# Both feed-forward stages of a hybrid layer in four units of 256 tokens in place of two of 512

### What does this kernel compute?

```python
# x: (16, 512, 128); D = 128, H = 16 heads of HD = 8, L = 64, E = 8 experts
def ffn(x, gamma1, Wq, bq, Wdown, bdown, Wup, bup, Wo, bo, gamma2, Wg, bg, We):
    h = rmsnorm(x, gamma1)
    q = (h @ Wq + bq).reshape(b, t, H, HD)
    kv = ((h @ Wdown + bdown) @ Wup + bup).reshape(b, t, H, 2 * HD)
    k, v = jnp.split(kv, 2, axis=-1)
    att = jnp.einsum('bthd,btgd->bthg', q, k) / np.sqrt(HD)
    att = jax.nn.softmax(att, axis=-1)
    out = jnp.einsum('bthg,btgd->bthd', att, v).reshape(b, t, D)
    x = x + (out @ Wo + bo)
    h2 = rmsnorm(x, gamma2)
    gate = jax.nn.softmax(h2 @ Wg + bg, axis=-1)
    return x + jnp.einsum('btd,edf,bte->btf', h2, We, gate)

x = x + state_space(layernorm(x))
x = x + ffn(layernorm(x))
x = x + recurrence(layernorm(x))
x = x + ffn(layernorm(x))
```

### What was edited?

A unit is now half a batch: `UT` = 2 blocks of 128 tokens, `UP` = 256 tokens, `UNITS` = 4 units per core, so there are six rounds. Tiles that held four blocks now hold two, and operations over a whole unit are half as wide. The pieces for blocks 2 and 3 are gone from every body, and the scores of both blocks of a unit are begun in its `pre` round. The total work in tokens is as before; the operations that are issued once per unit are issued twice as often.

```diff
+    UT, UNITS, UP = NT // 2, 2 * B, NT // 2 * P
...
+        def unit(x, n):
+
+            at = n.index() % 2 * UT
+            return x[:, n.index() // 2, at:at + UT, :]
...
@@ gpsimd
-                if mid:
-                    values(mid, 2)
...
-                    pool.tensor_tensor(xr[:, :, :], x1[:, :, :], x_in[:, post.index(), :, :], ALU.add).then_inc(xr_ready, 1)
-                if mid:
-                    values(mid, 3)
-
-            pipelined(pool, body)
+                    pool.tensor_tensor(xr[:, :, :], x1[:, :, :], unit(x_in, post), ALU.add).then_inc(xr_ready, 1)
+
+            pipelined(pool, body, UNITS)
@@ scalar
                 if post:
                     mixture(post, 0)
-                if mid:
-                    exponentials(mid, 3)
+                if pre:
+
+                    act.wait_ge(kv_ps, pre.count())
+                    for a, dst in enumerate((kk[:, :, :], v[:, pre.slot, :, :])):
+                        act.activation(dst, ps[:, KV0, :].rearrange("p (m a x) -> p m a x", a=2, x=DM)[:, :, a, :],
+                                       ACT.Copy).then_inc(qkv_ready, 1)
                 if post:
                     mixture(post, 1)
...
-                if post:
-                    mixture(post, 2)
-                    mixture(post, 3)
@@ vector
                     less_maximum(mid, 0)
                     less_maximum(mid, 1)
-                    scores(mid, 2)
                 if post:
                     attended(post)
...
                 if mid:
-                    scores(mid, 3)
                     weighted(mid, 0)
                 if post:
                     logits(post)
                 if mid:
-                    less_maximum(mid, 2)
                     weighted(mid, 1)
                 if post:
                     gates(post)
-                if mid:
-                    less_maximum(mid, 3)
-                if post:
                     experts(post, 0)
-                if mid:
-                    weighted(mid, 2)
-                if post:
-                    experts(post, 1)
                 if pre:
                     scores(pre, 0)
                     scores(pre, 1)
                 if post:
-                    experts(post, 2)
-                if mid:
-                    weighted(mid, 3)
-                if post:
-                    experts(post, 3)
+                    experts(post, 1)
```

More of the change, by code:

```diff
@@ L102, in diagonal, with norm_statistics @@
                              pattern=pattern, channel_multiplier=1))
-def norm_statistics(nc, link, src, stats, mv):
-    for tb in range(NT):
+def norm_statistics(nc, link, src, stats, mv, blocks=NT):
+    for tb in range(blocks):
         last = nc.vector.bn_stats(stats[:, tb, :], src[:, tb, :])
     link(last)
-    nc.vector.memset(stats[:, NT, :], 0.0)
-    for tb in range(NT):
+    nc.vector.memset(stats[:, blocks, :], 0.0)
+    for tb in range(blocks):
         last = nc.vector.bn_aggr(mv[:, tb, :], stats[:, tb, :])
@@ L627, in feed_forward @@
         first = sb("first", [P, P])
[L628 to L632, removed]
@@ L633, in feed_forward @@
-        ms2, r2 = sb("ms2", [P, NT]), sb("r2", [P, NT])
-        hn, hT, down = sb("hn", [P, NT, DM]), sb("hT", [P, T]), sb("down", [LAT + 1, T])
-        kk, v = sb("k", [P, NT, DM]), sb("v", [P, 2, NT, DM])
+        minus_half, rms_eps = sb("minus_half", [P, UT]), sb("rms_eps", [P, UT])
+        z, zb = sb("z", [P, UT, DM]), sb("zb", [P, 2, UT, DM])
+        stats, mv, stats2, mv2 = sb("stats", [P, UT + 1, 6]), sb("mv", [P, UT, 2]), sb("stats2", [P, UT + 1, 6]), sb("mv2", [P, UT, 2])
+        var, rstd, ms, r1 = sb("var", [P, UT]), sb("rstd", [P, UT]), sb("ms", [P, UT]), sb("r1", [P, UT])
@@ L636, in feed_forward @@
+        minus_mean, shift = sb("minus_mean", [P, UT]), sb("shift", [P, UT])
+        ms2, r2 = sb("ms2", [P, UT]), sb("r2", [P, UT])
+        hn, hT, down = sb("hn", [P, UT, DM]), sb("hT", [P, UP]), sb("down", [LAT + 1, UP])
+        kk, v = sb("k", [P, UT, DM]), sb("v", [P, 2, UT, DM])
         qk = sb("qk", [P, 2, HD, FH * FH])
         pv = sb("pv", [P, 2, DM, FH])
-        top, s, tot = sb("top", [P, NT, FH]), sb("s", [P, NT, FH, FH]), sb("tot", [P, NT, FH])
-        attn, attnT = sb("attn", [P, NT, DM]), sb("attnT", [P, T])
@@ L640, in feed_forward @@
-        x1, xr, h2, h2T = sb("x1", [P, NT, DM]), sb("xr", [P, NT, DM]), sb("h2", [P, NT, DM]), sb("h2T", [P, T])
-        lg, lmax, gsum = sb("lg", [P, NT, EX]), sb("lmax", [P, NT]), sb("gsum", [P, NT])
-        mix, comb = sb("mix", [P, 2, DM, EX]), sb("comb", [P, NT, DM])
+        top, s, tot = sb("top", [P, UT, FH]), sb("s", [P, UT, FH, FH]), sb("tot", [P, UT, FH])
+        attn, attnT = sb("attn", [P, UT, DM]), sb("attnT", [P, UP])
+        x1, xr, h2, h2T = sb("x1", [P, UT, DM]), sb("xr", [P, UT, DM]), sb("h2", [P, UT, DM]), sb("h2T", [P, UP])
@@ L643, in feed_forward @@
+        lg, lmax, gsum = sb("lg", [P, UT, EX]), sb("lmax", [P, UT]), sb("gsum", [P, UT])
+        mix, comb = sb("mix", [P, 2, DM, EX]), sb("comb", [P, UT, DM])
         ps = ctx.enter_context(nc.psum_tensor(tag + "ps", [P, 8, 512], F32))
@@ L693, in values @@
                     pool.wait_ge(qkv_ready, n.count())
-                pool.wait_ge(p_ready, n.count(NT, tb + 1))
+                pool.wait_ge(p_ready, n.count(UT, tb + 1))
                 if tb >= 2:
-                    pool.wait_ge(o_done, n.count(NT, tb - 1))
+                    pool.wait_ge(o_done, n.count(UT, tb - 1))
                 pool.tensor_tensor(pv[:, tb % 2, :, :].rearrange("p (h d) g -> p h d g", d=HD),
@@ L725, in body @@
                     pool.wait_ge(z_ready, pre.count())
-                    pool.tensor_tensor(zb[:, pre.slot, :, :], z[:, :, :], bc(bo[:, :].unsqueeze(1), P, NT, DM),
+                    pool.tensor_tensor(zb[:, pre.slot, :, :], z[:, :, :], bc(bo[:, :].unsqueeze(1), P, UT, DM),
                                        ALU.add).then_inc(zb_ready, 1)
-                if mid:
-                    values(mid, 2)
                 if post:
                     if post.c > 0:
-                        pool.wait_ge(xn_ready, post.near(-1).count(NT))
+                        pool.wait_ge(xn_ready, post.near(-1).count(UT))
                     pool.wait_ge(ms2_ready, post.count())
-                    pool.tensor_tensor(xr[:, :, :], x1[:, :, :], x_in[:, post.index(), :, :], ALU.add).then_inc(xr_ready, 1)
-                if mid:
-                    values(mid, 3)
-            pipelined(pool, body)
+                    pool.tensor_tensor(xr[:, :, :], x1[:, :, :], unit(x_in, post), ALU.add).then_inc(xr_ready, 1)
+            pipelined(pool, body, UNITS)
         @block.scalar
@@ L753, in mixture @@
                 if tb >= 2:
-                    act.wait_ge(summed, n.count(NT, tb - 1))
+                    act.wait_ge(summed, n.count(UT, tb - 1))
                 for half in range(2):
-                    act.wait_ge(ex_ps, n.count(2 * NT, 2 * tb + half + 1))
+                    act.wait_ge(ex_ps, n.count(2 * UT, 2 * tb + half + 1))
                     for e in range(half * HE, (half + 1) * HE):
@@ L772, in body @@
                     act.wait_ge(r2_ready, post.count())
-                    for tb in range(NT):
+                    for tb in range(UT):
                         last = act.activation(h2[:, tb, :], x1[:, tb, :], ACT.Copy, scale=r2[:, tb:tb + 1])
@@ L782, in body @@
                     act.wait_ge(shift_ready, pre.count())
-                    for tb in range(NT):
-                        last = act.activation(z[:, tb, :], x_in[:, pre.index(), tb, :], ACT.Identity, bias=shift[:, tb:tb + 1],
+                    for tb in range(UT):
+                        last = act.activation(z[:, tb, :], unit(x_in, pre)[:, tb, :], ACT.Identity, bias=shift[:, tb:tb + 1],
                                               scale=rstd[:, tb:tb + 1])
@@ L795, in body @@
                     act.activation(lg[:, :, :], lg[:, :, :], ACT.Exp).then_inc(eg_ready, 1)
-                if mid:
-                    exponentials(mid, 2)
                 if pre:
                     act.wait_ge(hT_ps, pre.count())
-                    act.activation(hT[:, :], ps[:, KV0, :], ACT.Copy, scale=g1[:, :]).then_inc(hT_ready, 1)
+                    act.activation(hT[:, :], ps[:, KV0, 0:UP], ACT.Copy, scale=g1[:, :]).then_inc(hT_ready, 1)
                     act.wait_ge(down_ps, pre.count())
-                    act.activation(down[0:LAT, :], ps[0:LAT, KV0 + 1, :], ACT.Identity, bias=bdown[:, :]).then_inc(down_ready, 1)
+                    act.activation(down[0:LAT, :], ps[0:LAT, KV0 + 1, 0:UP], ACT.Identity, bias=bdown[:, :]).then_inc(down_ready, 1)
                 if post:
                     mixture(post, 0)
-                if mid:
-                    exponentials(mid, 3)
-                if post:
-                    mixture(post, 1)
                 if pre:
@@ L813, in body @@
                     for a, dst in enumerate((kk[:, :, :], v[:, pre.slot, :, :])):
```

(58 more changed lines are left out.)

18 lines of the change are left out of this document (9 added, 9 removed).

### What does the profiler show before the change?

How to read it: one execution, slowest core, us unless ns; L and a number is a source line. 1 busy time by engine, 2 the same in 40 slices (tenths; PEclk the granted TensorE clock), 3 DMA queues, 4 the chain that set the end, 5 groups by cost and what they waited for, 6 DMA issues and landing times. The chain is left out here.

```text
span 1301.3 us, 34943 instructions; the slowest of 8 cores (1297.1 to 1301.3 us)
## 1 busy us (share of the span) xinstructions
PE 1073.0 (82%) x13227; PEld 670.2 (52%) x13231; DVE 825.7 (63%) x1224; ACT 542.2 (42%) x1522; POOL 245.7 (19%) x192
## 2 busy tenths in 40 slices
PE   5586777656842999999999999999999999756765
PEld 2132335522321566666666666666666666454542
DVE  2799926756672976666666666666666663242773
ACT  3685412145660344444444444444444444562243
POOL 5467725523340000000000000000000000012660
PEclk9698988877975999999999999999999999877786
DMA  3000030000088534343333232423343420100000
GB/s 78 1 1 1 0 66 1 0 1 0 13 103 102 124 69 88 68 88 66 92 80 93 65 91 66 107 65 89 66 91 81 93 63 13 22 1 0 1 1 16
DMA packets 93605, 67.18 MB, mean 52 GB/s; under 512 B 73729, under 2 KB 83074, under 8 KB 89218
## 3 DMA queue, kind: packets, MB, share of 16 engines
q1 hardware_dynamic: 92818, 64.06, 24.6%
q10 hardware_dynamic: 624, 0.88, 0.3%
HBM read 54.44 MB, written 10.49 MB: 50 GB/s over the span
## 5 line engine op out<-in xcount | busy, mean ns | idle before, releaser
L1829 PE MATMUL rc_ps<-rc_state,rc_step_m 64*64 64x64 f32 x8192 | 459.9, 230 | 0.8 <-issue 0.8
L1809 ACT ACTIVATE rc_state<-rc_ps 128x128 f32<-128x128 f32 x1024 | 284.6, 278 | 409.7 <-PE rc_ps L1829 409.1
L1829 PEld LDWEIGHTS rc_ps<-rc_state,rc_step_m 64*64 64x64 f32 x8192 | 318.9, 133 | 139.0 <-issue 57.6
L1820 PE MATMUL rc_ps<-rc_v_blk,rc_k_blk 72*128 72x128 bf16 x1024 | 234.8, 229 | 0.0
L128 PE MATMUL rc_ps<-zeros 128*128 128x128 bf16 (+1 forms) x861 | 191.9, 240 | 29.0 <-PEq L92 28.9
L1780 DVE COPY rc_sq_out<-rc_ps 128x512 f32<-128x512 f32 x64 | 44.3, 691 | 231.2 <-PE rc_ps L1846 231.2
L1909 POOL TENSOR_TENSOR po_y<-po_o,po_rms 128x512 f32<-128x512 f32 x4 | 5.7, 1432 | 769.8 <-DVE po_rms L2001 769.8
L1820 PEld LDWEIGHTS rc_ps<-rc_v_blk,rc_k_blk 72*128 72x128 bf16 x1024 | 97.8, 96 | 69.1
L128 PEld LDWEIGHTS rc_ps<-zeros 128*128 128x128 bf16 x863 | 85.4, 99 | 41.4 <-issue 31.5
L1846 PE MATMUL rc_ps<-rc_state,rc_q_blk 128*8 128x128 f32 x2048 | 104.1, 274 | 0.9 <-issue 0.5
L989 PE MATMUL f_ps<-f_qk,ident 128*128 128x256 f32 x256 | 72.7, 451 | 27.5 <-DVE f_qk L852 27.4
(11 more groups left out here) (259 smaller groups left out, 1116.0 us busy)
## 6 DMA issues: line engine op xcount, KB each, us to landing
rc_k_row<-kr_d SPq DMA_DIRECT2D x128, 256.0 KB, 5.4
rc_v_lean<-vp_d SPq DMA_DIRECT2D x60, 144.0 KB
rc_k_lean<-kp_d SPq DMA_DIRECT2D x180, 24.0 KB
sq_d<-rc_sq_out SPq DMA_DIRECT2D x128, 32.0 KB
vp_d<-pr_v_parts SPq DMA_DIRECT2D x8, 384.0 KB, 6.6
by_token<-sq_d SPq DMA_DIRECT2D x32, 64.0 KB, 3.0
kp_d<-pr_k_parts SPq DMA_DIRECT2D x8, 192.0 KB, 7.6
prw_cv<-in_L_attn_b_v_conv_w SPq DMA_DIRECT2D x1, 1024.0 KB, 7.4
```

The costliest lines, as they stand in the source:

```text
L1809: act.activation(state[:, b, (t + 1) % RING, :, :], ps[:, 2 * b + t % 2, 0:HH * RV].rearrange("p (h v) -> p h v", v=RV), ACT.Tanh).then_in ...
L1820: nc.tensor.matmul(ps[:, 2 * b + t % 2, 0:HH * RV].rearrange("p (h v) -> p h v", v=RV), k_blk[b][:, c % 2, t % TC, :, :].rearrange("r j n ...
L1829: last = nc.tensor.matmul(ps[at, 2 * b + t % 2, h * RV:(h + 1) * RV], step_m[at, c % 2, t % TC, b * HH + h, :, :].rearrange("p e n -> p (e ...
```

### How fast was the old version?

| what | value |
|---|---|
| time, median of 3 runs | 1303.43 us (1301.85 to 1304.41) |
| the profiled execution | 1302.93 us, span of its slowest core 1301.3 us |
| whole span: PE, DVE, ACT, POOL busy | 82%, 63%, 42%, 19% |
| first feed-forward stage, 179.8 to 305.0 us | 125.2 us: PE 78.7, DVE 72.4, ACT 39.3, POOL 50.2 busy |
| second feed-forward stage, 1173.0 to 1297.6 us | 124.6 us: PE 84.8, DVE 69.6, ACT 39.8, POOL 49.5 busy |

### What was predicted before the run?

It took each feed-forward stage to be bound by waits between engines, not by an engine. Six rounds summed to 164.5 us per stage against 124.6; twice gave 1383, lowered to 1375 us for overlapping gaps, range 1345 to 1395.

### What happened to the run time?

Slower: a run takes 6.6% more time than it did.

The changed kernel is slower: 1.0657 times the kernel before (95% interval 1.0609 to 1.0705), about 1389 us against 1303. The ratio leaves out executions in which some cores were slowed at a lower clock: in six of the ten timed ones a core took 1531 to 1720 us at a mean clock of 0.64 to 0.77, and the median of all ten is 1534.3 us.

The account below looks back on a forecast made before the run.

Parts of the forecast that it names:

- Filling: First round of a stage, a unit entering alone: from 18.2 us to an estimated 12.5, because its work goes by token.
- the round without a leaving unit: Round of a stage with only an entering and a middle unit: from 32.8 us to about 26.
- The two full rounds: New rounds with entering, middle and leaving units: 33.5 us, and 38.5 with a mixture left over from the round before.
- the two score blocks with the first product: Start of a round: two score blocks one after the other, 12.6 us with the first product, not halving.
- the entering unit's powers and small operations on GpSimd: In a full round on GpSimd: two powers and four small operations after the first weighting of the values, about 3.4 us.
- The round without an entering unit: Round after the full ones, with a middle and a leaving unit: some 32.5 us in place of 45.1.
- emptying: Last round of a stage: from 28.5 us to about 21, entered in the sum as 21.5.
- The sum for a stage: Six rounds of one feed-forward stage added up: 164.5 us against 124.6, 40 more; twice gives 1383 for the kernel.
- gaps that might overlap better: Allowance on the whole kernel: some gaps overlap better than the terms add them, so 1375 us rather than 1383.
- the leftover mixture ahead of the score maxima: In ScalarE's and VectorE's queues: the mixture left from the round before lengthens a full round from 33.5 to 38.5 us.
- The GpSimd step: GpSimd program order: the leaving unit's power (1.0 us) comes only after the entering unit's operations, about 3.4 us.

### Why was the prediction right, and where a term was off?

The main cause: a round of the feed-forward loop is one chain of waits through all engines, most of which does not shrink with the tokens, and the change makes six rounds per stage out of four, with two full ones (a unit entering, one in the middle, one leaving) that did not exist before. With units of 512, 256 and 128 tokens a stage took 124.6, 161.1 and 239.1 us with the same arithmetic; a full round took 33 us with 256 tokens and 29 with 128. A little under half of the loss is this; with the order of two pieces mended the kernel was still 1.0279 times the one before, against 1.0657. The rest is order within a round, a fault that arises only where one unit leaves while another enters, which the kernel before never had: TensorE took the entering unit's scores before the leaving unit's last expert matmuls, and GpSimd the entering unit's norm before the leaving unit's.

Step by step, for the second stage:

- Filling (the first round, a unit entering alone) was put at 12.5 us and took 11.9; the round without a leaving unit was put at 26 and took 26.35.
- The two full rounds were put at 33.5 and 38.5 us and took 33.05 and 38.1. Within them two sizes were too large: the two score blocks with the first product took 11.3 us, not 12.6, and the entering unit's powers and small operations on GpSimd 2.7, not 3.4. The full rounds are the 71 us that the shorter other rounds do not pay back: those saved 18.2 + 32.8 + 45.1 + 28.5 - 11.9 - 26.35 - 30.8 - 20.9 = 34.65.
- The round without an entering unit was put at 32.5 and took 30.8; emptying was put at 21.5 and took 20.9.
- The sum for a stage was 164.5 us; the second took 161.1 and the first 162.6. From the total of 1383 us, 8 were then taken off for gaps that might overlap better, with no row behind them; the two stages came out 5 us below the sum, so that allowance came near by luck. The forecast was 72 us more than before, the stages grew by 77, and the ratio gives 86 (about 1389 us). The last 9 come mostly from which core is slowest: in one of the three executions behind the ratio four cores took 1390 to 1398 us, and the others 1377 to 1383.

The term that was off is the leftover mixture ahead of the score maxima, priced at 5 us per round (38.5 less 33.5). The two full rounds did differ by 5.05 us, but what the leftover costs is more: with the second expert block's matmuls alone moved ahead of the scores, each of the two rounds that carry such a leftover fell by 7 us and the kernel by about 32. In the second full round 5.5 us of that are the order, and 1.7 come from the scores, which ran at a granted clock of 1.00 in place of 0.81. It was also not seen that this term and the GpSimd order were mere order, and together a little over half of the loss: with both mended the two full rounds took 29.5 and 29.3 us.

The GpSimd step, that the leaving unit's power waits behind the entering unit's two powers and four small operations, held: with that power alone moved ahead the cores took about 11 us less.

The clock is at most a small part. TensorE's granted clock in the stage fell from 0.78 to 0.72 and its busy time rose by 5.5 us, out of 36.5 that the stage grew. With both orders mended the clock was back at 0.78 and TensorE's busy time at 85.4 us (84.8 before), and the stage still took 139.4 us in place of 124.6. With 40 matmuls of zeros in each long gap the clock was 0.81 and the stage only 2.2 us shorter; as the zeros ended 4 to 7 us before the chain's next matmul in the full rounds, what a clock raised in the chain itself would give was not shown. The Trainium skill (TensorE: Matmul & The Clock Gate, Part 1: The HAM clock gate) says that the throttled clock is the default and activity lifts it. The trace agrees on the direction: the expert matmuls took 865 ns each on average in the stage, and 694 ns before the change, when less waiting stood around them.

That operations of half the width do not take half the time is a smaller part of the same thing; no run prices it by itself. ScalarE's copy of the turned second norm, from TensorE's result, took 0.69 us for 512 columns and 0.47 for 256, GpSimd's power 1.02 us for four columns and 0.71 for two. The Trainium skill (VectorE: DVE Perf Modes, The TRN2 errata) says that VectorE and ScalarE pay a fixed extra time per instruction on operands in SBUF, which weighs more the smaller the operand. The trace agrees: VectorE's operation for the variance, from SBUF, took 0.16 us with four columns and 0.15 with two.

### What carries over to other kernels?

Before a pipeline is cut finer, write out one full round as a chain through the engines' queues and split it into what goes with the unit's size and what does not. The finer cut wins only if the shorter filling and emptying (here 14 us per stage) exceed the full rounds it adds, less what the remaining ones save (here 71 less 21 us). Where a round gets both an entering and a leaving unit for the first time, look again at the order of pieces in every queue: here one move of four matmuls was worth 7 us a round.

### What had not been expected of the hardware

In the profiled execution of the changed kernel, core 0 ran the recurrence at full clock until 743 us. Then, 2 us after an idle gap of 0.84 us at 740 us, the granted clock fell to 0.5 and stayed there until the recurrence was over, with TensorE busy without a break. A gap of 0.8 us stood earlier on the same core (between 625 and 650 us) and one on core 2 (between 600 and 700 us), and the clock stayed at 1.00 after both. Busy time by stretch on core 0:

```profile
650.00:730.00 80.00, 80.00 (x1410) 53.84 (x1410) 52.30 (x79) 33.05 (x120) 0.00 (x0) 1.00 0.42 81
730.00:745.00 15.00, 14.16 (x237) 9.46 (x235) 11.72 (x16) 5.67 (x21) 0.00 (x0) 0.94 0.50 93
745.00:800.00 55.00, 55.00 (x611) 34.21 (x609) 23.30 (x29) 14.43 (x52) 0.00 (x0) 0.50 0.21 55
800.00:1300.00 500.00, 500.00 (x5528) 311.92 (x5530) 209.81 (x296) 130.46 (x470) 0.00 (x0) 0.50 0.20 50
```

That cost this core about 250 us. Of 13 executions of the changed kernel 8 had at least one core at 1530 us or more, and of 12 of its three versions with other orders 9 had one at 1499 or more; of 18 of the kernel before one had a core so long (1627.0 us, mean clock 0.66). So it came oftener with the change, in code that the change does not touch. What brings it about is open: no run was made on it.

A second thing stands in the timeline of the second full round above. The negated mean (`f_minus_mean`) took VectorE 0.16 us in the kernel before, and 1.25 us here: it ended at 1305.97, when GpSimd's product, begun at 1301.47, ended (1305.95). In the kernel with units of one block the same operation read 2.47 us and ended at 1366.93, GpSimd's product at 1366.91. The other VectorE operations around it took 0.5 us or less while the product ran. GpSimd's next work waits for its own product anyway, so nothing here shows that this cost time.
